# Wider edge gathers, an earlier start of the dense path, and one dense block fewer

### Which function is being tuned?

```python
# layer 0: sum, maximum and mean of the edge features by destination
out1 = segment_sum(edge_attr, dst); out2 = segment_max(edge_attr, dst); out3 = out1 / max(cnt, 1)
h = concat([x, out1, out2, out3, u[0]])
x = layernorm(x + (relu(h @ W1 + b1) @ W2 + b2) + x)
# layer 1: weighted messages from the source nodes
agg = segment_sum(x[src] * edge_weight[:, None], dst)
h = agg + epsilon * x
h = relu(layer_norm(h @ w1.T + b1) * g1 + beta1)
x = layernorm(x + relu(layer_norm(h @ w2.T + b2) * g2 + beta2))
```

### Which lines change?

Three things are changed together. The rows of edges of a node are gathered in three pieces of 16 and two tail pieces of 8 (both placed from the end of the node's edges: the last 8, and the 8 that begin 16 before the end), in place of seven of 8 and one of 8; the slots stay 64. The dense path has 21 blocks in place of 22, so phase two has 29 steps in place of 28; the first of them gathers only its second half, and the last leaves out one group of four gathers that holds only padding. And the preparation of dense block 0, its pair rows and its first one-hot tiles are made between the last two blocks of phase one; the waits for x1 and for the second layer's weights move to their first use. Some PSUM banks change places, and the steps of the dense MLP are shifted by one piece.

```diff
-CHUNK = 8
-FULL = 7
+CHUNK = 16
+TAIL = CHUNK // 2
+FULL = 3
...
-DENSE = 22
+DENSE = 21
+LISTS = DENSE + DENSE % 2 + 2
...
-        msgb, aggb, adjb, pairb = seg[0], seg[1], hid, [wide, misc]
+        msgb, aggb, adjb, pairb = seg[0], hid[0], [wide, misc], [seg[1], hid[1]]
...  GpSimd, phase one
-                last_row = wait_for_bound(ell_idx_ready, s.i + 1, EP - CHUNK)
-                for j in range(FULL + 1):
-                    pool.indirect_dma_start(ell[s.par][:, j * CHUNK * EF:(j + 1) * CHUNK * EF], None,
+                last_row = wait_for_bound(ell_idx_ready, s.i + 1, EP - TAIL)
+                for j in range(FULL + 2):
+                    lo = min(j * CHUNK, FULL * CHUNK + (j - FULL) * TAIL)
+                    pool.indirect_dma_start(ell[s.par][:, lo * EF:(lo + (CHUNK if j < FULL else TAIL)) * EF], None,
...  GpSimd, phase two
-                for half in range(2):
-                    last_row = wait_for_bound(msg_ps, i * 2 - 1 + half, NP - 1)
-                    for g in range(half * 4, half * 4 + 4):
+                for half in range(1 if i == 0 else 0, 2):
+                    last_row = wait_for_bound(msg_ps, i * 2 - 2 + half, NP - 1)
+                    for g in range(half * 4, min(half * 4 + 4, GROUPS - (s == STEPS - 1))):
...  TensorE
+            def last1s(m, n):
+                last1(m)
+                pairs(0)
+                last1(n)
...
             def sum_piece(b, r):
+                if b == 0 and r == 0:
+                    pe.wait_ge(x1_ready, BLOCKS)
...
-                    if r == 2 and b >= 1:
+                    if r == 3 and b >= 1:
                         turn_h2(den, b - 1)
-                    if r == 4 and b >= 1:
+                    if r == 5 and b >= 1:
                         second2(den, b - 1)
...
-                pipelined(pe, phase1, each(last1))
-                pairs(0)
-                pe.wait_ge(w1_in, 16 * 8)
-                pe.wait_ge(x1_ready, BLOCKS)
+                pipelined(pe, phase1, last1s)
...  VectorE
             def maxima(s):
-                for n in (CHUNK // 2, CHUNK // 4):
+                for n in (CHUNK // 2, CHUNK // 4, CHUNK // 8):
...
-                for n in (4, 2):
+                for n in (2,):
...
+            def last1s(m, n):
+                mean(m, True)
+                prepare(0)
+                norm0(m)
+                mean(n, True)
+                dve.wait_ge(seg_ps, 2 * STEPS)
+                make(0)
+                make(1)
+                norm0(n)
+                for j in range(2, READY):
+                    make(j)
...
-                pipelined(dve, phase1, each(last1))
+                pipelined(dve, phase1, last1s)
                 for j in range(2):
                     dve.memset(acc[j], 0.0)
-                prepare(0)
-                dve.wait_ge(w1_in, 16 * 8)
-                for n in range(READY):
-                    make(n)
```

More of the change, by code:

```diff
@@ L122, in pipelined @@
         step(at(n), at(n - 2) if n >= 2 else None, True)
-    for lo, hi, dense in ((2, DENSE // 2, True), (DENSE // 2, STEPS // 2, False)):
+    for lo, hi, dense in ((2, LISTS // 2, True), (LISTS // 2, STEPS // 2, False)):
         with eng.Fori(lo, hi) as it:
@@ L133, in first_piece, with halves_before @@
     return -(-(s - FIRST) * DENSE * PIECES // (STEPS - FIRST))
+def halves_before(s, half):
+    return max((s - FIRST) * 2 + half - 1, 0)
 def made_before(k):
@@ L192, in build @@
         start = sb("start", [P, BLOCKS])
-        idx_f = sb("idx_f", [P, BLOCKS, FULL + 2])
+        idx_f = sb("idx_f", [P, BLOCKS, FULL + 3])
         full_cap = sb("full_cap", [P, BLOCKS, FULL])
@@ L229, in build @@
         rinv_b = [sb(f"rinv_b{j}", [EF, P]) for j in range(2)]
-        chunk_max = sb("chunk_max", [P, FULL + 1, EF])
+        chunk_max = sb("chunk_max", [P, 8, EF])
         max_n = [sb(f"max_n{j}", [P, EF]) for j in range(2)]
@@ L239, in build @@
         rstd_d = sb("rstd_d", [P, 1])
-        ell_idx = [sb(f"ell_idx{j}", [P, FULL + 2], I32) for j in range(2)]
+        ell_idx = [sb(f"ell_idx{j}", [P, FULL + 3], I32) for j in range(2)]
         bad = sb("bad", [P, 8])
@@ L313, in build @@
         iota_i = early(WIDE, dt=I32)
-        eights_i = early(CHUNK, dt=I32)
-        eights_f = early(CHUNK)
+        firsts_i = early(FULL + 1, dt=I32)
+        firsts_f = early(FULL + 1)
         limit_i = early(BLOCKS - 1, 1, I32)
@@ L342, in build @@
         skipped = early(BLOCKS * FULL).rearrange("p (b j) -> p b j", j=FULL)
-        flat, room, taken[0] = chunk_max[:, :, :].rearrange("p j f -> p (j f)"), (FULL + 1) * EF, 0
+        flat, room, taken[0] = chunk_max[:, :, :].rearrange("p j f -> p (j f)"), 8 * EF, 0
         few = early(BLOCKS)
@@ L386, in build @@
                   stats_d, mv_d, std_d, rstd_d)
-        list_d = nc.dram_tensor("list_d", [DENSE, P, SLOTS * 2], I32).ap()
+        list_d = nc.dram_tensor("list_d", [LISTS, P, SLOTS * 2], I32).ap()
         keys_in, dn_in, win_in, u_in = sem("keys_in"), sem("dn_in"), sem("win_in"), sem("u_in")
@@ L474, in load_edges @@
                     wait(sp, seg_ps, s.i * 2 - 1 + half)
-                    rows = t["attr"].rearrange("(s g p c) f -> s p g (c f)", g=GROUPS, p=P, c=COLS)
+                    rows = t["attr"][0:EP, :].rearrange("(s g p c) f -> s p g (c f)", g=GROUPS, p=P, c=COLS)
                     sp.dma_start(attr[half].rearrange("p (g c) f -> p g (c f)", c=COLS),
@@ L511, in last1 @@
                 load_x(m)
+                if not m.last():
+                    for j in range(2):
+                        sp.wait_ge(list_in[j], LISTS // 2 * 16)
+                        sp.wait_ge(list_out[j], (LISTS // 2 - 1) * 16)
+                    load_list(0)
+                    load_list(1)
             def store_list(s):
@@ L551, in edges @@
                 i = s - FIRST
-                wait(sp, msg_ps, (i - 1) * 2)
+                wait(sp, msg_ps, halves_before(s - 1, 0))
                 wait(sp, wonehot_ready, i - 1)
@@ L575, in phase2 @@
                         store_y(gat, s - 3 - DENSE, s - 3)
-                    if r == 7 and b >= 1:
-                        store_y(den, b - 1, b - 1)
+                    if r == 1 and b >= 2:
+                        store_y(den, b - 2, b - 2)
             with sp.If(is_fast(sp)):
                 pipelined(sp, phase1, each(last1))
[L582 to L585, removed]
                 sp.wait_ge(onehot_ready, STEPS)
                 edges(FIRST)
-                load_list(0)
-                load_list(1)
                 sp.wait_ge(z_ps, BLOCKS)
@@ L594, in _ @@
                     phase2(s)
+                store_y(den, DENSE - 2, DENSE - 2)
                 store_y(gat, STEPS - 3 - DENSE, STEPS - 3)
@@ L623, in _ @@
             pool.iota(iota_i, pattern=[[1, WIDE]], base=0, channel_multiplier=0).then_inc(consts_ready, 1)
-            pool.iota(eights_i, pattern=[[CHUNK, CHUNK]], base=0, channel_multiplier=0).then_inc(consts_ready, 1)
+            pool.iota(firsts_i, pattern=[[CHUNK, FULL + 1]], base=0, channel_multiplier=0).then_inc(consts_ready, 1)
             pool.iota(ahead_i, pattern=[[P, STEPS]], base=SPAN - P - WIDE, channel_multiplier=0).then_inc(consts_ready, 1)
@@ L654, in phase1 @@
             def phase1(s, m, dense):
-                wait(pool, list_in[s.par], s.uses * 16 if dense else DENSE // 2 * 16)
+                wait(pool, list_in[s.par], s.uses * 16 if dense else LISTS // 2 * 16)
                 wait(pool, ell_used, s.i - 1)
@@ L670, in phase1 @@
                 if dense:
-                    last_row = wait_for_bound(list_out[s.par], s.uses * 16, EP - CHUNK)
+                    last_row = wait_for_bound(list_out[s.par], s.uses * 16, EP - TAIL)
                     pool.indirect_dma_start(lists[s.par][:, :, :].rearrange("p k c -> p (k c)"), None, t["lists"],
-                                            bass.IndirectOffsetOnAxis(ap=ell_idx[s.par][:, FULL + 1:FULL + 2], axis=0),
+                                            bass.IndirectOffsetOnAxis(ap=ell_idx[s.par][:, FULL + 2:FULL + 3], axis=0),
                                             bounds_check=last_row, oob_is_err=False
@@ L818, in last1 @@
                 second(m)
+            def last1s(m, n):
+                last1(m)
+                pairs(0)
+                last1(n)
             def messages(s, half):
                 i = s - FIRST
-                if half == 0:
+                if half == 0 or i == 0:
                     pe.wait_ge(wonehot_ready, i + 1)
                     wait(pe, msg_added, i)
-                else:
-                    pe.wait_ge(msg_copied, i * 2 + 1)
+                if half == 1:
+                    wait(pe, msg_copied, halves_before(s, 1))
                 for g in range(half * 4, half * 4 + 4):
-                    pe.wait_ge(gath_in[g], i * 16 * COLS + 16 * COLS)
+                    if s < STEPS - 1 or g < GROUPS - 1:
+                        pe.wait_ge(gath_in[g], (i + half) * 16 * COLS)
```

(58 more changed lines are left out.)

### What does the profiler show before the change?

How to read it: one execution, slowest core, us unless ns; L and a number is a source line. 1 busy time by engine, 2 the same in 40 slices (tenths; PEclk the granted TensorE clock), 3 DMA queues, 4 the chain that set the end, 5 groups by cost and what they waited for, 6 DMA issues and landing times.

```text
span 2139.6 us, 48283 instructions
## 1 busy us (share of the span) xinstructions
PE 1946.3 (91%) x18352; PEld 1749.9 (82%) x18352; DVE 1610.4 (75%) x2720; ACT 492.7 (23%) x1412; POOL 1530.4 (72%) x1378
## 2 busy tenths in 40 slices
PE   1689999999999997899999999999999999999996
PEld 1578988889999997888888788887888888888884
DVE  7677877888888884677867787787777777787774
ACT  3111222222222221122222222222222222222221
POOL 4778778877878770777777777677667777676770
PEclk9999999999999999899999999999999999999998
DMA  5777677677878872333333333333333333333340
GB/s 183 246 234 236 224 246 248 232 256 248 266 243 262 255 246 70 102 105 103 106 104 106 109 110 107 99 105 106 98 99 101 104 103 106 92 105 95 104 105 14
DMA packets 197775, 325.28 MB, mean 152 GB/s; under 512 B 57660, under 2 KB 151985, under 8 KB 197630
## 3 DMA queue, kind: packets, MB, share of 16 engines
q0 software_dynamic: 75312, 205.57, 32.1%
q1 hardware_dynamic: 115004, 111.23, 16.2%
q10 hardware_dynamic: 7314, 6.50, 0.9%
HBM read 377.37 MB, written 14.34 MB: 183 GB/s over the span
## 4 chain that ended last, share of the span: by engine, by line
PE 62%; DVE 16%; POOL 6%; DVEq 6%; issue 5%; DMA 3%; ACT 2%; POOLq 0%; ACTq 0%
PE segB L885 17%; PE hidA L764 10%; PE hidB L764 9%; PE zb L796 7%; DVEq L1233 6%; POOL arena L685 5%; PE segA L833 4%; PE segA L741 3%; PE hidA L871 2%; PE hidB L871 2%; DVE arena L1524 2%; DMA arena<-attr_in,ell_idx 2%; PE maxb L913 2%; PE zb L901 2%; POOL arena L665 2%
## 5 line engine op out<-in xcount | busy, mean ns | idle before, releaser
L685 POOL DMA_INDIRECT arena<-x_d,src_t x896 | 917.2, 1024 | 368.1 <-issue 267.5
L665 POOL DMA_INDIRECT arena<-attr_in,ell_idx x392 | 552.4, 1409 | 148.2 <-issue 93.3
L885 PEld LDWEIGHTS segB<-by_node,x_sb 128*128 128x128 f32 x4312 | 491.4, 192 | 19.4 <-issue 12.5
L885 PE MATMUL segB<-by_node,x_sb 128*128 128x128 f32 x4312 | 497.9, 276 | 4.1 <-ACT by_node L1115 3.9
L1524 DVE TENSOR_TENSOR arena<-arena 128x3072 f32<-128x3072 f32 x98 | 250.6, 2557 | 44.9 <-DMA arena<-attr_in,ell_idx 41.2
L796 PE MATMUL zb<-first_layer,hT 128*128 128x256 f32 x784 | 180.4, 384 | 3.8 <-ACT hT L1055 3.8
L796 PEld LDWEIGHTS zb<-first_layer,hT 128*128 128x128 f32 x784 | 147.1, 193 | 22.7 <-issue 3.9
L871 PE MATMUL hidA<-arena 128*128 128x98 f32 x848 | 117.5, 283 | 25.8 <-DVE arena L1462 20.3
L871 PEld LDWEIGHTS hidA<-arena 128*128 128x128 f32 x848 | 107.3, 196 | 39.2 <-issue 20.9
L1115 ACT ACTIVATE by_node<-hidA 128x392 f32<-128x392 f32 x176 | 88.0, 500 | 196.4 <-PE hidA L871 196.3
L1427 DVE TENSOR_TENSOR arena<-arena,segA 128x320 f32 x28 | 13.7, 488 | 154.1 <-PE segA L844 153.9
(11 more groups left out here) (225 smaller groups left out, 3550.4 us busy)
## 6 DMA issues: line engine op xcount, KB each, us to landing
arena<-attr_in SPq DMA_DIRECT2D x98, 768.0 KB, 6.1
arena<-x_d,src_t POOLq DMA_INDIRECT x896
arena<-attr_in,ell_idx POOLq DMA_INDIRECT x392
xT_b<-xT_in SPq DMA_DIRECT2D x49, 128.0 KB
xn_b<-x_in SPq DMA_DIRECT2D x49, 128.0 KB
x_d<-x_sb ACTq DMA_DIRECT2D x49, 128.0 KB
y_out_d<-onehot SPq DMA_DIRECT2D x49, 128.0 KB
rinv_b<-rinv_d SPq DMA_DIRECT2D x49, 48.0 KB
```

The lines of the kernel that those rows point to most:

```text
L665: pool.indirect_dma_start(ell[s.par][:, j * CHUNK * EF:(j + 1) * CHUNK * EF], None, t["attr"], bass.IndirectOffsetOnAxis(ap=ell_idx[s.par] ...
L685: pool.indirect_dma_start(gath[g][:, c, :], None, x1_d, bass.IndirectOffsetOnAxis(ap=src_t[s % 2][:, g * COLS + c:g * COLS + c + 1], axis= ...
L885: mm = pe.matmul(aggb[:, k * P:(k + 1) * P], x1_sb[:, q, k * P:(k + 1) * P], adj[:, q, :], start=(q == order[0] and k == 0), stop=(q == or ...
```

### How fast was the old version?

| | |
|---|---|
| time, median of 3 runs | 2140.8 us (2136.02 to 2142.55) |
| profiled execution | 2141.45 us, span 2139.6 us, granted TensorE clock 0.977 |
| TensorE (PE) busy | 1946.3 us, 91% |
| VectorE (DVE) busy | 1610.4 us, 75% |
| GpSimd (POOL) busy | 1530.4 us, 72% |
| ScalarE (ACT) busy | 492.7 us, 23% |

### Did it help?

Faster: a run takes 2.9% less time than it did.

The kernel after took 2077.07 us (median of 4 runs, 2075.18 to 2079.55) against 2139.14 us before (4 runs, 2136.02 to 2142.55): a ratio of 0.971, 95% interval 0.969 to 0.9731, or 62 us less. In a later series, beside the kernel before, it took 2075.07 us against 2143.66 us, ratio 0.9693 (0.9671 to 0.9715). The profiled execution after has a span of 2073.3 us, before 2139.6 us.

What follows compares the result with a forecast made beforehand. The prediction took TensorE to bound the later steps of phase one and GpSimd's gathers to bound phase two after the change. It summed 2140.8 − 25 − 10 − 18 to about 2088 us, range 2066 to 2116 us.

Steps and rivals of the forecast that it cites:

- 25 us less in phase one: Phase one: five edge gathers in place of eight free the early steps, which also gather lists; 25 us less.
- 10 us from an earlier start of the dense path: Between the phases: one-hot tiles made earlier let TensorE build dense block 0 while GpSimd waits for x1; 10 us less.
- 18 us in phase two: Phase two: one dense block fewer for TensorE, more gathers for GpSimd; roughly 20 us less, entered as 18 in the sum.
- 1.41 us and up to 0.38 us of gap for each: Phase one: GpSimd's price of one edge gather; eight need 14.3 us, five 9 us, perhaps 11.
- The opposite risk named: Both phases: 6 KB rows move as slowly as two of 3 KB, gathers land later; about 2155 us, chance of slower 0.05.
- The 20.3 us of waiting for one-hot tiles: Phase two's dense path: TensorE waits 20.3 us in all for first one-hot tiles before building.
- The 34: Phase two: TensorE saves 34 us by one dense block fewer, less the gathered one replacing it (about 8 us).
- 16 us of added gathers: Phase two: GpSimd has 908 gathers in place of 896, at 1.32 us each; 16 us more gathering.
- 45 us of waits that vanish: Phase two: some 45 us of GpSimd's waits disappear, set against its added gathering.
- 58 of such waits: Phase two before the change: GpSimd has about 58 us of other waits beside its gathers.
- GpSimd becomes the limit of phase two: Phase two: GpSimd's 908 gathers take 1200 us, with no slack left, so they set the phase's time.

### Why the prediction came out close, and which of its terms did not

The forecast was 2088 us with a range of 2066 to 2116 us, made of 25 us less in phase one, 10 us from an earlier start of the dense path and 18 us in phase two, 53 us in all. Measured were 2077.07 us, 62 us less than before. The direction and the two main causes held; each of the three shares was off, two too small (25 and 18 us, where the traces show 35 and 29) and one too large, and that they partly cancel is luck; and one reading of what limits phase two was too simple.

**The main cause** is GpSimd's time in phase one. Before, it had to issue eight edge gathers in each step, and while it also gathered lists its step took 16.2 us, more than the 14.8 us that TensorE needs. It reached TensorE through VectorE, which takes the maximum of the gathered rows and waited 41.2 us for them. With the edges in five pieces GpSimd has 264.5 us of slack in phase one, VectorE waits 2.9 us, TensorE runs without a pause from 140 us to the end of the phase, and phase two's gathers start at 814.8 us in place of 849.9. With the eight pieces put back alone the kernel took 2120.45 us, 37 to 45 us more. The second cause is the dense block taken away: with 22 dense blocks and all else kept the kernel took 2099.28 us, against 2075.07 us in the same series, 24 us.

**Phase one, forecast 25 us: right mechanism, too small.** The two traces show 35 us (last output matmul of phase one done at 842.0 us before, 806.9 us after). No sum led to the 25 us. The trace before has nearly all of it: 16.2 less 14.8 us in each of 22 list steps is 31 us. The gather's price was also a mixture. The forecast took 1.41 us and up to 0.38 us of gap for each, 9 us for five; in the kernel after five took (274.0 + 101.4) / 49 = 7.7 us, because 1.41 us was the mean of an undisturbed 1.0 to 1.1 us and of gathers that VectorE's maxima held up.

**Instruction time or data movement.** The opposite risk named was that long rows move as slowly as two short ones and stretch the early steps. The extra bytes came (the software queue moved 216.28 MB in place of 205.57), and TensorE still stopped idling. A kernel with four empty gathers added to each step, 0.1 MB of traffic more, took 2177.75 us, with phase one 103 us longer. What counts here is how long GpSimd is kept, not how many bytes the rows have.

**The earlier start, forecast 10 us: too large, and not settled.** The 20.3 us of waiting for one-hot tiles that the forecast cited are those of the whole phase; at its start TensorE waited 6.9 us for the first tile of block 0, behind 4.7 and 2.0 us for the input of the pair rows. TensorE's first building matmul did move 12.7 us ahead (806.8 us, against 819.5 us with this part undone). The wait for the last store of x1 did not shorten: from the last output matmul to the first gather it is 849.9 − 842.0 = 7.9 us before and 814.8 − 806.9 = 7.9 us after. With the early start undone alone the kernel took 2083.3 us; that is 0 to 9 us, depending on whether ratios, medians or spans are compared.

**Phase two, forecast 18 us: the terms were nearly right and were put together wrongly.** The 18 us are 34 less 16: what a dense block saves TensorE, less what 12 more gathers cost GpSimd. (The 34 should have been 22.6 + 17.6 − 8 = 32.) But if GpSimd becomes the limit, its own balance counts, and this stood in the forecast too: 16 us of added gathers against 45 us of waits that vanish, 29 us less. The traces show 29: GpSimd's own time went from 917.2 + 267.5 = 1184.7 to 927.5 + 269.2 = 1196.7 us, 12 more, and its waits for TensorE from 48.4 (the forecast had 58 of such waits) to 7.3 us, 41 less.

**"GpSimd becomes the limit of phase two": only just.** It had 7.3 us of waits left, which reads like a hard limit. But with 57 gathers left out, 75 us of its time, the kernel took 2069.81 us, only 5 to 12 us less. So TensorE, with its waits for VectorE's tiles, stands that close behind the gathers. What less work of TensorE alone would give wasn't tried.

Undone one by one, the parts come to 37 to 45 us (the eight pieces), 24 us (the dense block) and 0 to 9 us (the early start), 61 to 78 us together, against 62 to 69 us measured for the whole. The half step that phase two leaves out, the shifted steps of the dense MLP and the exchanged PSUM banks were not tried alone.

### What carries over to other kernels?

Count a gathering engine by instructions and not by bytes: where each gather holds it for the same time whatever the rows' length, fewer and longer rows are worth up to count times that time, in the stages where its sum per step exceeds the busiest engine's, and little in the others. Take that comparison step by step (16.2 against 14.8 us here) before sizing the gain, since a whole-span share of 72% hid it. Take the price of an instruction from its median or its undisturbed records, and ask what the long records run beside. When work is moved between two engines of which one waits for the other, the waits that vanish less the work added is the forecast, and the gain ends where the waits are used up; whether the other engine is close behind is seen by taking work away from the first, not from its lack of waits.

### What did the runs show of the hardware that was not expected?

**The length of a gather's rows did not change GpSimd's time for it.** The gap between two gathers was 0.30 us, and the median record 1.06 us with 3 KB rows only (the kernel before), 1.00 us with rows of 6 KB and 3 KB (the kernel after), 1.00 us with rows of 1 KB (phase two) and 1.00 us with rows that are all out of bounds.

**A gather waited for VectorE's maximum.** Nearly once in each step of the kernel before a gather took 2 to 4 us. It is always the one that runs while VectorE takes the first and longest maximum of a step (3.36 us on 128 x 3072 float32, both inputs in SBUF). The kernel before, with the lengths of VectorE's two operations in that step behind it (min/median/max ns):

```profile
567.98 1.81 POOL L665 DMA_INDIRECT arena<-attr_in,ell_idx  x1 [0.30 <-issue]
568.83 5.18 DVE L1524 TENSOR_TENSOR arena<-arena 128x3072 f32<-128x3072 f32 x2
570.09 2.96 POOL L665 DMA_INDIRECT arena<-attr_in,ell_idx  x1 [0.30 <-issue]
573.36 1.53 POOL L665 DMA_INDIRECT arena<-attr_in,ell_idx  x1 [0.30 <-issue]
575.19 1.00 POOL L665 DMA_INDIRECT arena<-attr_in,ell_idx  x1 [0.30 <-DVE chunk_max L1526]
```

```profile
L1524 DVE TENSOR_TENSOR arena<-arena x2: 1759/2555/3351, 568.8 to 572.3; 128x3072 f32<-128x3072 f32 x1, 128x1536 f32<-128x1536 f32 x1
```

The kernel with four empty gathers in each step, where another gather of the step meets the maximum:

```profile
204.40 6.23 DVE L1557 TENSOR_TENSOR arena<-arena 128x3072 f32<-128x3072 f32 x3 [1.79 <-DMA empty<-lists_in,ell_idx]
204.81 3.81 POOL L676 DMA_INDIRECT arena<-attr_in,ell_idx  x1 [0.30 <-issue]
208.93 1.52 POOL L676 DMA_INDIRECT arena<-attr_in,ell_idx  x1 [0.30 <-issue]
210.76 1.37 POOL L676 DMA_INDIRECT arena<-attr_in,ell_idx  x1 [0.30 <-issue]
```

The kernel after, where it is the list gather, and where GpSimd then pauses until the maxima are through:

```profile
220.23 6.22 DVE L1549 TENSOR_TENSOR arena<-arena 128x3072 f32<-128x3072 f32 x3
221.50 2.95 POOL L681 DMA_INDIRECT lists<-lists_in,ell_idx  x1 [0.30 <-issue]
227.31 0.46 POOL L666 CAST ell_idx<-idx_f 128x6 int32 x1 [2.86 <-DVE chunk_max L1551]
```

The maximum of 568.83 ends at 572.18 us and the gather of 570.09 at 573.05 us, 0.87 us later; in the other two it is 208.62 − 207.76 = 0.86 and 224.45 − 223.59 = 0.86 us. So it is wherever a gather runs over the end of that maximum: 48 times in the kernel before, 12 in the kernel after and 47 in the one with empty gathers, each time with 0.85 to 0.92 us from the end of the maximum to the end of the gather. Gathers of phase one that overlap a maximum take 2.0 to 2.2 us in the mean in all three kernels, the others 1.01 to 1.09 us. A wait for room in the queue wouldn't tie the end of a gather to the end of VectorE's operation. What the two share isn't shown, and no run altered the maxima.

With this the step of GpSimd adds up, as an estimate: nine gathers at 1.30 us, 1.3 us for the row numbers and (552.4 − 392) / 49 = 3.3 us of holding up are 16.3 us in a list step before, where 16.2 were measured; one gather fewer gives 15.0 us in the later steps, where 14.8 were measured, so that GpSimd had hardly any slack there either.

The Trainium skill, Perfetto Trace Analysis, DMA Instruction — SWDGE (GPSIMD), states that the record ends when the last descriptor is generated, not when the data is there. The page of the profile after agrees for the gathers of phase two: 1021 ns a record and 2.8 us from issue to landing.
